# Tokens by row parity, conv3 with 128 stationary tokens, h2 in one operation and conv3's bias by matmul

### Which function is being tuned?

```python
x = x + conv_block(ln_c(x))       # ln_c: layer norm over the 128 channels
t = to_tokens(x)
x = from_tokens(t + ffn(ln_t(t)), x)

def conv_block(x):
    h = relu(bn1(conv1x1(x, w1)))               # 128 -> 64
    h = relu(bn2(conv3x3(h, w2, groups=32)))    # 64 -> 64, two channels a group
    h = bn3(conv1x1(h, w3))                     # 64 -> 128
    return relu(h + x)
# ffn: flags and nibbles of a token go through two sets of three 40x40 layers;
# the rounded results are added to a few channels
```

### What was edited?

The host orders the tokens of a group by row parity first: tokens 0 to 447 are parity 0 and 448 to 895 are parity 1. So conv1 reads 448 adjacent tokens for each parity, `h2_sb` is one 128 x 448 tile written by one operation (partitions 0 to 63 hold parity 0's channels, 64 to 127 those of parity 1), and conv3 takes 128 of its columns against a `w3_sb` that is zero in the other parity's rows; the fourth tile straddles the parities and takes two matmuls of 64 tokens. The bias has three bf16 rows in `bias3` (its parts by successive remainders), and two bf16 matmuls of ones write it to `p3` ahead of the wait for h2; conv3 accumulates on it. The split of the bias is done once, on VectorE and by one more small matmul in the setup. The load of late constants grows by 128 columns.

```diff
 def spread_conv3(_):
-    nc.tensor.matmul(p3[:, 0:2 * C], ones[:], diag[:], start=True, stop=True).then_inc(bn3_psum, 1)
+    nc.tensor.matmul(p3[:, 0:C], ones[:], diag[:], start=True, stop=True)
+    nc.tensor.matmul(p3[0:3, 512:512 + C], shift3[:], ident_bf[:], start=True, stop=True).then_inc(bn3_psum, 1)
...
 def conv1(g):
-    w1_sb[:, HALF * h:HALF * h + HALF], zt_sb[:, v, :, 64 * o:64 * o + 64],
+    w1_sb[:, HALF * h:HALF * h + HALF], zt_sb[:, v].rearrange("p j t -> p (j t)")[:, NH * o:NH * o + NH].rearrange("p (j a) -> p j a", j=NJ),
...
 def conv3(g):
-    v = g % RING
-    pe.wait_ge(h2_ready, 2 * (g + 1))
     if g == 0:
         pe.wait_ge(setup_steps, CONV3_SETUP)
     if g >= 1:
         pe.wait_ge(x1_steps, 2 * g - 1)
+    for lo, hi in ((0, 512), (512, NT)):
+        nc.tensor.matmul(p3[:, lo:hi].rearrange("p (j c) -> p j c", c=C), ones_bf[:],
+                         bias3[:, None, :].to_broadcast([P, (hi - lo) // C, C]), start=True, stop=True, skip_group_check=True)
+    pe.wait_ge(h2_ready, g + 1)
     for j in range(NJ):
         for o in range(NO):
-            last = nc.tensor.matmul(p3[CM * o:CM * o + CM, P * j:P * j + P], h2_sb[:, j, o], w3_sb[:, o],
-                                    start=True, stop=True)
+            lo, hi = max(P * j, NH * o), min(P * (j + 1), NH * (o + 1))
+            if lo < hi:
+                last = nc.tensor.matmul(p3[lo - P * j:hi - P * j, P * j:P * j + P], h2_sb[:, lo - NH * o:hi - NH * o], w3_sb[:, o],
+                                        start=False, stop=True, skip_group_check=True)
     last.then_inc(c3_psum, 1)
...
 def h2_out(g):
-    for o in range(NO):
-        rows = slice(CM * o, CM * o + CM)
-        nc.scalar.activation(h2_sb[rows, :, o].rearrange("p j (a k) -> p j a k", k=NK),
-                             p2[rows, 0:NH].rearrange("p (k j a) -> p j a k", k=NK, j=NJ), ACT.Relu,
-                             scale=bn_scale[rows, BN_SCALE2:BN_SCALE2 + 1],
-                             bias=bn_bias[rows, BN_SCALE2:BN_SCALE2 + 1]).then_inc(h2_ready, 1)
+    nc.scalar.activation(h2_sb[:].rearrange("p (j a k) -> p j a k", j=NJ, k=NK),
+                         p2[:, 0:NH].rearrange("p (k j a) -> p j a k", k=NK, j=NJ), ACT.Relu,
+                         scale=bn_scale[:, BN_SCALE2:BN_SCALE2 + 1],
+                         bias=bn_bias[:, BN_SCALE2:BN_SCALE2 + 1]).then_inc(h2_ready, 1)
...
-GROUP_ORDER = (0, 2, 4, 6, 1, 3, 5, 7)
+GROUP_ORDER = (0, 2, 4, 5, 6, 1, 3, 7)
```

More of the change, by code:

```diff
@@ L114 @@
 L_W3 = L_V2 + 2 * 3 * 2 * HALF
-L_L0 = L_W3 + C
+L_L0 = L_W3 + NO * C
 L_L1 = L_L0 + 2 * 2 * U0
@@ L136, in build @@
         v2_sb = late_sb[:, L_V2:L_W3].rearrange("p (h d m) -> p h d m", h=2, d=3)
-        w3_raw = late_sb[:, L_W3:L_L0]
+        w3_raw = late_sb[:, L_W3:L_L0].rearrange("p (o c) -> p o c", o=NO)
         l0_raw = late_sb[0:FB, L_L0:L_L1]
@@ L144, in build @@
         bn_tmp = sb("bn_tmp", [P, 4])
-        diag = sb("diag", [P, 2 * C])
+        diag = sb("diag", [P, C])
         ones = sb("ones", [P, P])
+        ones_bf = sb("ones_bf", [P, P], BF16)
+        shift3 = sb("shift3", [P, 3], BF16)
+        shift3_rest = sb("shift3_rest", [P, 1])
+        bias3 = sb("bias3", [P, C], BF16)
         w3_sb = sb("w3_sb", [P, NO, C])
@@ L162, in build @@
         win = sb("win", [P, 2, WLEN])
-        h2_sb = sb("h2_sb", [P, NJ, NO, NH // NJ])
+        h2_sb = sb("h2_sb", [P, NH])
         o_sb = sb("o_sb", [P, RING, NJ, C])
@@ L252, in build @@
         post_steps = [sem(f"post_steps{n}") for n in range(2)]
-        BN3_DIAG = 3
-        CONV3_SETUP = BN3_DIAG + 1 + 2 * NO
-        N_SETUP = CONV3_SETUP + 9 + UNITS + 2
+        BN3_DIAG = 7
+        CONV3_SETUP = BN3_DIAG + 2
+        N_SETUP = CONV3_SETUP + 8 + UNITS + 2
         N_BN = 5
-        N_CLEARED = 7
+        N_CLEARED = 8
         BN_SCALE1, BN_SCALE2, BN_SCALE3 = 0, 2, 3
@@ L415, in conv2 @@
                         if g >= 1:
-                            pe.wait_ge(h2_ready, 2 * g)
+                            pe.wait_ge(h2_ready, g)
                     first = WSLOT * NK * v + WPAD + 2 * dx
@@ L832, in _ @@
                 nc.gpsimd.memset(feat[:], 0.0).then_inc(rings_cleared, 1)
-                nc.gpsimd.memset(h2_sb[:], 0.0).then_inc(rings_cleared, 1)
+                nc.gpsimd.memset(bias3[:], 0.0).then_inc(rings_cleared, 1)
+                nc.gpsimd.memset(ones_bf[:], 1.0).then_inc(rings_cleared, 1)
                 nc.gpsimd.memset(l0_sb[:], 0.0).then_inc(rings_cleared, 1)
@@ L944, in fold_conv3 @@
                     dve.wait_ge(bn_folded, N_BN)
-                    nc.vector.tensor_scalar(diag[:, 0:C], ident, bn_scale[:, BN_SCALE3:BN_SCALE3 + 1], None, ALU.mult).then_inc(setup_steps, 1)
-                    nc.vector.tensor_scalar(diag[:, C:2 * C], ident, bn_bias[:, BN_SCALE3:BN_SCALE3 + 1], None, ALU.mult).then_inc(setup_steps, 1)
+                    nc.vector.tensor_scalar(diag[:], ident, bn_scale[:, BN_SCALE3:BN_SCALE3 + 1], None, ALU.mult).then_inc(setup_steps, 1)
+                    nc.vector.tensor_copy(ident_bf[:], ident).then_inc(setup_steps, 1)
+                    shift = bn_bias[:, BN_SCALE3:BN_SCALE3 + 1]
+                    nc.vector.tensor_copy(shift3[:, 0:1], shift).then_inc(setup_steps, 1)
+                    dve.wait_ge(setup_steps, 4)
+                    nc.vector.tensor_tensor(shift3_rest[:], shift, shift3[:, 0:1], ALU.subtract).then_inc(setup_steps, 1)
+                    dve.wait_ge(setup_steps, 5)
+                    nc.vector.tensor_copy(shift3[:, 1:2], shift3_rest[:]).then_inc(setup_steps, 1)
+                    dve.wait_ge(setup_steps, 6)
+                    nc.vector.tensor_tensor(shift3[:, 2:3], shift3_rest[:], shift3[:, 1:2], ALU.subtract).then_inc(setup_steps, 1)
                 def split_conv3(_):
-                    k = BN3_DIAG
                     dve.wait_ge(late_loaded, 16)
@@ L953, in split_conv3 @@
                     dve.wait_ge(bn3_psum, 1)
[L954 to L960, removed]
+                    nc.vector.tensor_tensor(w3_sb[:], w3_raw, p3[:, None, 0:C].to_broadcast([P, NO, C]), ALU.mult).then_inc(setup_steps, 1)
+                    nc.vector.tensor_copy(bias3[0:3], p3[0:3, 512:512 + C]).then_inc(setup_steps, 1)
                 def split_layer0(_):
                     k = CONV3_SETUP
-                    nc.vector.tensor_copy(ident_bf[:], ident).then_inc(setup_steps, 1)
                     nc.vector.tensor_copy(first_bf[:], first_hit).then_inc(setup_steps, 1)
@@ L974, in split_layer0 @@
                     nc.vector.tensor_copy(part[:, 0], src).then_inc(setup_steps, 1)
+                    dve.wait_ge(setup_steps, k + 3)
+                    nc.vector.tensor_tensor(wide[:], src, part[:, 0], ALU.subtract).then_inc(setup_steps, 1)
                     dve.wait_ge(setup_steps, k + 4)
-                    nc.vector.tensor_tensor(wide[:], src, part[:, 0], ALU.subtract).then_inc(setup_steps, 1)
+                    nc.vector.tensor_copy(part[:, 1], wide[:]).then_inc(setup_steps, 1)
                     dve.wait_ge(setup_steps, k + 5)
-                    nc.vector.tensor_copy(part[:, 1], wide[:]).then_inc(setup_steps, 1)
+                    nc.vector.tensor_tensor(part[:, 2], wide[:], part[:, 1], ALU.subtract).then_inc(setup_steps, 1)
                     dve.wait_ge(setup_steps, k + 6)
-                    nc.vector.tensor_tensor(part[:, 2], wide[:], part[:, 1], ALU.subtract).then_inc(setup_steps, 1)
+                    nc.vector.tensor_scalar(wide[:], part[:, 0], pick[0], None, ALU.mult).then_inc(setup_steps, 1)
                     dve.wait_ge(setup_steps, k + 7)
-                    nc.vector.tensor_scalar(wide[:], part[:, 0], pick[0], None, ALU.mult).then_inc(setup_steps, 1)
+                    nc.vector.scalar_tensor_tensor(wide[:], part[:, 1], pick[1], wide[:], ALU.mult, ALU.add).then_inc(setup_steps, 1)
                     dve.wait_ge(setup_steps, k + 8)
-                    nc.vector.scalar_tensor_tensor(wide[:], part[:, 1], pick[1], wide[:], ALU.mult, ALU.add).then_inc(setup_steps, 1)
-                    dve.wait_ge(setup_steps, k + 9)
                     to = [(FW * t, l0_sb[FW * t:FW * t + FW, 0:2, :, U0 * t:U0 * t + U0].rearrange("p a s n -> p (a s) n"), 0, 4) for t in range(UNITS)]
@@ L1475, in _place @@
         early[:, first:first + part.size // P] = part.reshape(P, -1)
-    w3 = np.tile(f["w3"].reshape(CM, C), (NO, 1))
-    for first, rows, part in ((L_V2, P, v2), (L_W3, P, w3), (L_L0, FB, l0), (L_L1, UNITS * U0, l1), (L_L2, UNITS * U1, l2)):
+    w3 = np.zeros((NO, CM, NO, C), np.float32)
+    for o in range(NO):
+        w3[o, :, o] = f["w3"].reshape(CM, C)
+    for first, rows, part in ((L_V2, P, v2), (L_W3, P, w3.reshape(P, NO * C)), (L_L0, FB, l0), (L_L1, UNITS * U0, l1), (L_L2, UNITS * U1, l2)):
         late[:rows, first:first + part.size // rows] = part.reshape(rows, -1)
@@ L1483 @@
 IMAGE_DIMS = (PAIRS, 2, RING, NK, NO, NJ, NQ, C)
-GROUP_ORDER = (0, 2, 4, 6, 1, 3, 5, 7)
+GROUP_ORDER = (0, 2, 4, 5, 6, 1, 3, 7)
```

(6 more changed lines are left out.)

### What did one profiled run look like?

How to read it: one execution, slowest core, us unless ns; L and a number is a source line. 1 busy time by engine, 2 the same in 40 slices (tenths; PEclk the granted TensorE clock), 3 DMA queues, 4 the chain that set the end, 5 groups by cost and what they waited for, 6 DMA issues and landing times.

```text
span 166.4 us, 4432 instructions; the slowest of 8 cores (164.6 to 166.4 us)
## 1 busy us (share of the span) xinstructions
PE 150.7 (91%) x1420; PEld 94.8 (57%) x1420; DVE 142.9 (86%) x598; ACT 113.9 (68%) x228; POOL 117.4 (71%) x286
## 2 busy tenths in 40 slices
PE   7978879898979999999999999999899999987950
PEld 3434345455356684747667574766566666765730
DVE  1488678999989899798989989795999899899982
ACT  3039973878777978797887878789675555555730
POOL 8568821752814979697896969799687999994700
PEclk9999999999999999999999999999999999999995
DMA  5567646255171231526163413214050202002174
GB/s 144 129 218 231 116 144 126 54 120 112 56 130 40 53 108 30 134 111 108 62 182 101 147 24 114 56 50 120 2 162 1 110 4 112 4 4 110 65 309 177
DMA packets 6726, 16.98 MB, mean 102 GB/s; under 512 B 944, under 2 KB 2992, under 8 KB 6704
## 3 DMA queue, kind: packets, MB, share of 16 engines
q1 hardware_dynamic: 6560, 16.56, 35.1%
q10 hardware_dynamic: 144, 0.15, 0.3%
HBM read 7.13 MB, written 6.42 MB: 81 GB/s over the span
## 4 chain that ended last, share of the span: by engine, by line
PE 56%; ACT 14%; DVE 10%; DMA 7%; issue 5%; POOL 4%; SPq 1%; ACTq 0%; DVEq 0%; POOLq 0%
PE p L424 12%; PE pm L494 10%; PE p L494 8%; DMA x_sb<-x_dram 7%; PE p L441 5%; PE pt L380 4%; PE p L399 4%; PE ph L481 4%; ACT zt_sb L651 4%; PE p L526 3%; POOL z_sb L884 3%; ACT win L665 3%; PE pt L540 2%; ACT h_sb L677 2%; DVE stats L1008 2%
## 5 line engine op out<-in xcount | busy, mean ns | idle before, releaser
L870 POOL TENSOR_SCALAR o_sb<-o_sb,rs_sb 128x128 f32<-128x128 f32 x98 | 49.7, 519 | 0.2
L884 POOL TENSOR_SCALAR z_sb<-x_sb,rs_sb 128x128 f32<-128x128 f32 x60 | 34.8, 592 | 2.7 <-POOL rs_sb L858 2.7
L424 PE MATMUL p<-win,late_sb 128*32 128x448 f32 x336 | 34.3, 539 | 0.9 <-DMA win<-win 0.9
L854 POOL TENSOR_SCALAR rs_sb<-stats 128x14 f32<-128x14 f32 x19 | 4.6, 240 | 33.9 <-DVE rs_sb L1054 33.9
L677 ACT ACTIVATE h_sb<-p,bn_bias,bn_scale 64x448 f32<-64x448 f32 x28 | 20.2, 722 | 9.1 <-PE p L424 8.6
L1008 DVE BATCH_NORM_STATS2 stats<-x_sb 128x6 f32<-128x256 f32 x56 | 21.6, 414 | 5.3 <-DMA x_sb<-x_dram 5.3
L441 PE MATMUL p<-w_sb,h_sb 128*64 128x128 f32 x392 | 24.5, 276 | 1.5 <-ACT h_sb L677 1.2
L441 PEld LDWEIGHTS p<-w_sb,h_sb 128*64 128x64 f32 x392 | 21.1, 137 | 5.3 <-ACT h_sb L677 5.3
L710 ACT ACTIVATE h_sb<-ph 123x512 f32<-123x512 f32 (+1 forms) x38 | 19.9, 523 | 6.1 <-PE ph L481 5.4
L665 ACT ACTIVATE win<-p,bn_bias,bn_scale 64x448 f32<-64x448 f32 x28 | 20.2, 722 | 2.9 <-PE p L399 2.4
L424 PEld LDWEIGHTS p<-win,late_sb 128*32 128x32 f32 x336 | 10.7, 109 | 19.9 <-issue 19.7
(11 more groups left out here) (105 smaller groups left out, 253.5 us busy)
## 6 DMA issues: line engine op xcount, KB each, us to landing
out_dram<-o_sb SPq DMA_DIRECT2D x14, 448.0 KB, 2.7
x_sb<-x_dram SPq DMA_DIRECT2D x13, 448.0 KB, 5.0
win<-win SPq DMA_DIRECT2D x24, 114.0 KB, 2.3
late_sb<-late_dram SPq DMA_DIRECT2D x1, 544.0 KB, 5.2
win<-win SPq DMA_DIRECT2D x4, 85.5 KB, 2.4
x_sb<-x_dram SPq DMA_DIRECT2D x1, 256.0 KB, 3.2
x_sb<-x_dram SPq DMA_DIRECT2D x1, 192.0 KB, 5.3
early_sb<-early_dram ACTq DMA_DIRECT2D x1, 145.0 KB, 3.4
```

The costliest lines, as they stand in the source:

```text
L424: last = nc.tensor.matmul(p2[32 * b:32 * b + 32, 0:NH].rearrange("p (k a) -> p k a", k=NK), v2_sb[:, h, dx + 1, HALF * o:HALF * o + HALF], ...
L870: last = nc.gpsimd.tensor_scalar(o_sb[:, v, j], o_sb[:, v, j], rs_sb[:, w, 2, NJ + j:NJ + j + 1], rs_sb[:, w, 1, NJ + j:NJ + j + 1], ALU.m ...
L884: last = nc.gpsimd.tensor_scalar(z_sb[:, v, j], x_sb[:, v, j], rs_sb[:, v, 0, j:j + 1], rs_sb[:, v, 1, j:j + 1], ALU.mult, ALU.add)
```

### What were the times without the change?

| what | value |
| --- | --- |
| time, median of 3 runs | 167.41 us (167.23 to 168.62) |
| span of the profiled execution, slowest core | 166.4 us (cores 164.6 to 166.4) |
| granted TensorE clock, median of the dies | 0.996 and 0.990 |
| TensorE matmuls (PE) busy | 150.7 us, 91%, 1420 instructions |
| TensorE weight loads (PEld) busy | 94.8 us, 57%, 1420 |
| VectorE (DVE) busy | 142.9 us, 86%, 598 |
| ScalarE (ACT) busy | 113.9 us, 68%, 228 |
| GpSimd (POOL) busy | 117.4 us, 71%, 286 |
| chain that ended last, by engine | PE 56%, ACT 14%, DVE 10%, DMA 7%, issue 5%, POOL 4% |

### What happened to the run time?

The kernel now needs 2.1% more time.

The changed kernel takes 171.19 us (median of 4 runs, 171.0 to 171.34) against 167.57 us for the kernel before on the same chip: a ratio of 1.0206, 95% interval 1.0178 to 1.0234. It is slower, and above the range of the prediction. The span of the profiled execution grew from 166.4 to 169.5 us, at a granted TensorE clock of 0.995 and 0.994 of the two dies (0.996 and 0.990 before), so the clock is no part of it. The span before is that of a long execution: in 20 later ones of the same kernel the slowest core took 165.3 to 166.1 us.

A forecast was written before the change was run, and what follows sets the result against it. TensorE was taken to bound the dense middle; 0.4 us more for the bias against 0.38 us less waiting a group gave about 0 to +4 us over 14 groups, taken as +0.4: 167.8 us, range 165.6 to 170.2.

The forecast's parts named there:

- within 1%: Outcome for the whole kernel's time: change of at most 1% either way, chance 0.52; faster 0.22, slower 0.26.
- TensorE is the limit in the middle: Dense middle of the kernel: TensorE busy for 91% of the span, with 56% by the chain of waits.
- The bias costs 0.4 us a group: Two added bias matmuls on TensorE, 896 bf16 columns a group: estimated 0.4 us, at most 0.67 us.
- h2 ends earlier and the wait for it goes: Before conv3: h2 would end near 85.6 us instead of 86.3, removing the weight load's whole 0.38 us wait.
- ScalarE's saving of 10.2 us mostly becomes idle: On ScalarE after h2: the 10.2 us freed over 14 groups mostly becomes idle, as layer 0's result and yt don't move.
- Conv3 itself streams the same work ... should take about as long: Conv3 on TensorE: 12 full and 4 half instructions take about the 1.75 us of 28 half-width ones, at most 1.96.
- 0.4 us more against 0.38 us less: Sum for each group: 0.4 us added by the bias matmuls against 0.38 us of removed wait for h2.
- 0 to +4 us: Sum over 14 groups, up to 0.3 us more a group at the bounds, less what early groups absorb.
- The way to the other side: Where ScalarE's backlog held TensorE longer, waits for yt and zt shorten about 0.3 us in eight groups, giving 165.2 us.

### Why was the prediction wrong?

The prediction said 167.8 us, range 165.6 to 170.2, "within 1%" most likely; the change made the kernel 2.06% slower, 171.19 us. The main cause is added work on TensorE, which had little slack in the middle (0.27 us in a step, the time from one group's conv3 to the next group's) and none at the end, in the last three steps, where no newer group comes in: two bias matmuls of 0.38 us a group, and a conv3 that loses 0.34 us a group where its fourth tile changes from 128-token to 64-token matmuls and back. With the bias left out the changed kernel took 166.79 us, with the fourth tile done by one full matmul 167.2 us, with both left out 165.3 us. The two savings overlap, since in the middle either of them alone brings the step from 9.83 us down to 9.5, where the wait for `yt` ends it.

Point by point:

- That TensorE is the limit in the middle: right. TensorE had 56% of the chain before and has 82% after.
- The bias costs 0.4 us a group: right. From its start to conv3's it is 0.38 us, and where nothing waits the step grows by that.
- h2 ends earlier and the wait for it goes: right, in a middle step h2 ends at 86.25 us and conv3 starts at 87.24. That ScalarE's saving of 10.2 us mostly becomes idle was right too: with h2 in two operations again the changed kernel took 172.34 us, only 1.15 us more.
- "Conv3 itself streams the same work ... should take about as long", at most 1.96 us: this step failed. Its row grew from 1.75 to 2.06 us. By the columns it was sound: 12 full and four half instructions are as much as 28 half ones, and with full ones only conv3 takes 1.56 us from its start to the transpose of `yt`. But with the tile that straddles the parities it takes 1.90: around its four 64-token instructions there are gaps of 0.21, 0.16, 0.20 and 0.21 us where full instructions stand 0.11 us apart, 0.34 us in all. The Trainium skill, in TensorEngine Tiling (Array Packing), section Key Properties, says that a change of tiling mode, not merely of the tile, drains TensorE. The trace fits that: at both changes of width the weight load no longer runs ahead of its matmul, while from one 64-token instruction to the other of its pair only 0.007 us pass; the drain itself is not recorded. The prediction sized conv3 from a row of one width, which has no change inside.
- The sum, "0.4 us more against 0.38 us less" over 14 groups: the second term failed too. The 0.38 us was the mean idle time of the weight loads ahead of conv3, taken as if TensorE had it to give in every group. Some 0.17 us of it is the change of width from layer 0 to conv3 and no wait: that much idle time stands there at the end too, where h2 had ended 0.11 us before conv3 started. In the middle the true waits were 0.10 us for h2 and 0.17 for `yt`; TensorE's work grew there by 0.46 us and the step by 0.18, from 9.65 to 9.83 us. At the end there was no wait, and the whole 0.60 us shows, 8.21 to 8.81 us: 0.38 for the bias and 0.31 for conv3 (1.68 to 1.99 us up to the 32-column operation behind it), less 0.09 since it is no longer entered by a change of width. With the bias matmuls alone added to the kernel before, the middle step grew by 0.11 us and the one at the end by 0.37.
- The bounds of the sum, "0 to +4 us": the upper one counts the bias's bound alone (0.67 less 0.38 us); with conv3's own bound (1.96 against 1.75 us) it is 0.5 us a group, +7 us. The 3.6 us that came lie inside both; the forecast near the lower end, and a range cut at 170.2 us, did not follow from them.
- The way to the other side, later waits shortened by the freed ScalarE time, did not occur: in the middle those waits were gone already since TensorE was late.

The sum as measured, by starts of conv3 in the two traces: 0.3 us up to the fifth group, six middle steps at 0.18, three at the end at 0.5 (two at 0.60, one at 0.29 on the passage from the middle), and 0.2 us behind: the 3.1 us by which the span grew.

### What carries over to other kernels?

Take an engine's slack from the stages one by one: of a wait of 0.38 us, as a mean of 14 groups, TensorE had 0.10 us to give in the middle and nothing at the end, and idle time of the weight loads is not idle time of the matmuls. When a matmul is re-tiled, count the changes of the stationary operand's width in a run of matmuls as well as the columns; here one tile of 64 + 64 among full ones cost 0.34 us, more than the new form saved at the end with that tile full and the bias left out (0.12 us a step, 8.21 to 8.09). Before an operation of a less busy engine is moved to the one that bounds, ask what it frees: here ScalarE's 10 us were worth 1.15 us, and the kernel lost 3.6 us all the same.

### What did the runs show of the hardware?

- f32 matmuls of 128 columns, each with a new 128-column stationary operand, start 0.11 us apart, although the load of one is recorded with 0.19 us (mean 191 ns over conv3's 168): a load starts 0.11 us ahead of its matmul, while the one before it runs (14 instructions in 1.56 us).
- A change between a 128-column and a 64-column stationary operand shows as 0.20 to 0.21 us between starts, with the load no longer ahead of its matmul; behind each change one further gap is longer, 0.16 us between the pairs of 64 columns and 0.21 us between the full ones. Together they cost 0.34 us around four 64-column instructions.
- 64-column matmuls into the two halves of the output partitions start in pairs 0.007 us apart, a pair every 0.11 us (28 instructions in 1.68 us with the change behind them).
- The bias accumulated on costs conv3 nothing that can be seen: with and without the bias matmuls its full instructions follow each other at the same 0.11 us.
